# A transformer layer on eight cores: first norm by tokens, four heads to an expansion, weight conversions spread over the attention slots, section matmuls dealt by cost

## The edit

- The first norm is taken with tokens on the partitions: x is also given untransposed (xr), VectorE takes bn_stats of a tile of 128 tokens, GpSimd computes the inverse root with a power and normalises, and TensorE transposes the result 128 x 128 at a time.
- An expansion takes four heads and 1024 columns at once (16 instead of 64); its product is staged and copied to Q33 and K33 by 64 DMAs of SyncE's queue.
- In the prologue 8 groups of values are projected instead of 20; 13 follow in stage 0 and 11 in the stages after.
- The 80 conversions are no longer issued in two bursts: 10 go out in the prologue, 22 over two of every three slots of stage 0, and the other 48 at every second slot. Ring tiles are loaded by SyncE's queue instead of GpSimd's.
- The sections of the stages 1 to 3 are one list, dealt to the slots by an estimated matmul cost of each slot, without empty units. 1936 section matmuls are dealt there instead of 1872, and 776 follow after the slots instead of 752.
- ScalarE copies the up result out of PSUM, and GpSimd forms the product h and the centred residual, which VectorE did.
- The matmuls after the last slot use eight PSUM banks in turn.

```diff
--- before.py
+++ after.py
...
+STAGE0 = group("val", 1, range(8)) + group("val", 2, range(5))
+MAIN = (group("val", 2, range(5, 8)) + group("val", 3, range(2)) + group("wo", 0, range(8)) + norm2(0)
+        + group("val", 3, range(2, 8)) + gate_up(0) + group("down", 0, range(6))
+        + group("wo", 1, range(8)) + norm2(1) + group("down", 0, range(6, 8))
+        + gate_up(1) + group("down", 1, range(6))
+        + group("wo", 2, range(8)) + norm2(2) + group("down", 1, range(6, 8))
+        + gate_up(2) + group("down", 2, range(3)))
...
+def slot_cost(n):
+    c, p, i = where(n)
+    w = (512 - key_off(c, i)) / 512
+    cost = 0.84 + 3.07 * w + (0.35 if i >= 4 * c else 0)
+    for (G, k) in slot_rounds(c, p, i):
+        cost += 1.03 * round_width(G, k) / 512 + (0.35 if a_rounds(G)[k][1] == G // 8 else 0)
+    return cost
+def positions(items, lo, hi):
+    total = sum(MMS[k] for (k, _, _) in items)
+    cost = [slot_cost(n) for n in range(lo, hi)]
+    level = (total + sum(cost)) / (hi - lo)
+    out, at, acc = [], 0, 0.0
+    for x in cost:
+        acc += level - x
+        at = max(at, int(round(acc)))
+        out.append(at)
+    out[-1] = total
+    return out
+_p0 = positions(STAGE0, 0, 32)
+_p1 = positions(MAIN, 32, NSLOT)
...
+PRO = [("tr", 0, t) for t in range(4)] + [("pj", 0, n) for n in range(3)]
+for _c in range(NCH):
+    for _j in range(4):
+        PRO += [("val", 0, 4 * (_c - 2) + _j)] if _c >= 2 else []
+        PRO += [("tr", _c + 1, _j)] if _c < 3 else []
+    PRO += [("pj", _c + 1, n) for n in range(3)] if _c < 3 else []
+TURN = [6, 7, 2, 3, 0, 1, 4, 5]
+BANK_OF = {}
+_used = [0] * 8
+for _k, _key in enumerate(PRO + STAGE0 + MAIN):
+    _b = 6 + _k % 2
+    BANK_OF[_key] = (_b, _used[_b])
+    _used[_b] += 1
+_turn = TURN if (len(PRO) + len(STAGE0) + len(MAIN)) % 2 == 0 else [7, 6] + TURN[2:]
+for _k, _key in enumerate(TAIL):
+    _b = _turn[_k % 8]
+    BANK_OF[_key] = (_b, _used[_b])
+    _used[_b] += 1
...
+CONV_PRO = 10
+CONV_AT = {}
+_k = CONV_PRO
+for _n in range(NSLOT):
+    if _k < len(CONV) and (_n % 3 != 2 if _n < 32 else _n % 2 == 0):
+        CONV_AT[_n] = _k
+        _k += 1
+assert _k == len(CONV)
...
+    xt = [sb(f"xt_{i}", [128, 1024], F32, X + i * 4096) for i in range(4)]
...
+            def stage_in(n):
+                c, j = n // 4, n % 4
+                e.wait_ge(ex_mul, n + 1)
+                for hh in range(4):
+                    if j % 2 == 0:
+                        dst = Q33all[c][64 * (hh % 2):64 * (hh % 2) + 32, :]
+                        dst = dst.rearrange("q (g b s t) -> q g b s t", g=2, b=2, s=2)[:, j // 2, :, hh // 2, :]
+                    else:
+                        dst = K33all[64 * (hh % 2):64 * (hh % 2) + 32, :]
+                        dst = dst.rearrange("q (g b s t) -> q g b s t", g=2, b=2, s=2)[
+                            :, j // 2, :, hh // 2, c * 512:(c + 1) * 512]
+                    e.dma_start(out=dst, in_=stg[n % NSTG][hh * 32:(hh + 1) * 32, :].rearrange("q (b t) -> q b t", b=2)
+                                ).then_inc(kq_in[n], 16)
...
+            def load_ring(t):
+                src = CONV_NO[TILE_SRC[t]]
+                if TILE_SRC.index(TILE_SRC[t]) == t:
+                    e.wait_ge(wconv[src // CGRP], 16 * CGRP)
+                if t >= RING:
+                    e.wait_ge(tile_mm, t - RING + 1)
+                e.dma_start(out=ring[t % RING], in_=wscr[src]).then_inc(ld_ring[t % RING], 16)
...
+                for t in RING_AT[n]:
+                    load_ring(t)
...
+            def normalise1(T):
+                b = T % 4
+                e.wait_ge(p_mv, T + 1)
+                if T == 0:
+                    e.wait_ge(ld_cst, 80)
+                e.tensor_scalar(vare[b], mv[b][:, 1:2], EPS, None, ALU.add).then_inc(p_small, 1)
+                e.tensor_scalar(nmean[b], mv[b][:, 0:1], -1.0, None, ALU.mult).then_inc(p_small, 1)
+                e.wait_ge(p_small, 3 * T + 1)
+                e.tensor_tensor(rstd1[b], vare[b], cells[:, C_POW:C_POW + 1], ALU.pow).then_inc(p_small, 1)
+                e.wait_ge(p_small, 3 * T + 3)
+                if T >= 4:
+                    e.wait_ge(tr_mm, T - 3)
+                e.tensor_scalar(xn[b], xt[b], nmean[b], rstd1[b], ALU.add, ALU.mult).then_inc(p_app, 1)
...
+            for k in range(CONV_PRO):
+                e.wait_ge(ex_mul, 6 + k)
+                convert(k)
+            def centre2(c, m):
+                if m == 0:
+                    e.wait_ge(ln2_mean, c + 1)
+                if m >= 4:
+                    e.wait_ge(ln2_app, 8 * c + m - 3)
+                e.tensor_sub(cen[m % 4], res_of(c, m), mean2).then_inc(ln2_cen, 1)
+            def hidden(c, m):
+                wait_bank_read(e, ("gate", c, m))
+                wait_bank_read(e, ("up", c, m))
+                e.tensor_mul(h[m], act_g[m % 2], upc[m % 2]).then_inc(h_done, 1)
+            for n in range(NSLOT):
+                if n in CONV_AT:
+                    if n > 0:
+                        e.wait_ge(s_exp, n)
+                    convert(CONV_AT[n])
+                for (c, m) in APPLY_AT.get(n, ()):
+                    centre2(c, m)
+                for (kind, c, m) in READ_AT[n]:
+                    if kind == "up":
+                        hidden(c, m)
...
+            def fill_bank(key):
+                b, k = BANK_OF[key]
+                if k > 0:
+                    e.wait_ge(f_free[b], k)
+                elif b in (2, 3):
+                    e.wait_ge(a_red, N_A)
+                elif b in (0, 1):
+                    e.wait_ge(s_exp, NSLOT)
+                elif b in (4, 5):
+                    e.wait_ge(un_ev, 8 * NCH)
+                return bank(b)
...
+            def transposes(c, t):
+                T = 4 * c + t
+                fb = fill_bank(("tr", c, t)).bitcast(BF16)
+                e.wait_ge(p_app, T + 1)
+                for k in range(8):
+                    mm = e.transpose(fb[:, k * 128:(k + 1) * 128], xn[T % 4][:, k * 128:(k + 1) * 128], ident)
+                mm.then_inc(tr_mm, 1)
...
+            def expand(c, j):
+                n = 4 * c + j
+                if j == 0:
+                    for k in range(3):
+                        wait_bank_read(e, ("pj", c, k))
+                lhs1 = Ek1_sb if j % 2 else Eq1_sb
+                rhs2 = qk[2] if j % 2 else qk[1]
+                if n > 0:
+                    e.wait_ge(ex_copy, n)
+                for b in range(2):
+                    g = 2 * (j // 2) + b
+                    mm = e.matmul(bank(b), lhs1[:, g * 128:(g + 1) * 128], qk[0], start=True, stop=True)
+                mm.then_inc(ex1_mm, 1)
+                if n > 0:
+                    e.wait_ge(ex_mul, n)
+                for b in range(2):
+                    g = 2 * (j // 2) + b
+                    mm = e.matmul(bank(4 + b), E2_sb[:, g * 128:(g + 1) * 128], rhs2, start=True, stop=True)
+                mm.then_inc(ex2_mm, 1)
+            def value_matmuls(key):
+                _, c, u = key
...
+            def turned(c, t):
+                e.wait_ge(tr_mm, 4 * c + t + 1)
+                e.activation(xnT[c].rearrange("p (k t) -> p k t", k=8)[:, :, t * 128:(t + 1) * 128],
+                             f_bank(("tr", c, t)).bitcast(BF16).rearrange("p (k t) -> p k t", k=8),
+                             AF.Copy).then_inc(f_sem(("tr", c, t)), 1)
...
+                    e.activation(exsc[n % 2], bank(0, 2), AF.Copy).then_inc(ex_copy, 1)
+                    if c >= 2:
+                        values(0, 4 * (c - 2) + j)
+                    if c < 3:
+                        turned(c + 1, j)
+                if c < 3:
+                    for n in range(3):
...
+            def up_read(c, m):
+                key = ("up", c, m)
+                wait_tile(e, *key)
+                if 24 * c + m >= 2:
+                    e.wait_ge(h_done, 24 * c + m - 1)
+                e.activation(upc[m % 2], f_bank(key), AF.Copy, scale=63.5).then_inc(f_sem(key), 1)
...
+            def statistics(T):
+                b = T % 4
+                e.wait_ge(ld_x[b], 16 * (T // 4 + 1))
+                if T >= 4:
+                    e.wait_ge(p_app, T - 3)
+                for q in range(2):
+                    e.bn_stats(bst[b][:, 6 * q:6 * q + 6], xt[b][:, q * 512:(q + 1) * 512]).then_inc(p_bst, 1)
+                e.wait_ge(p_bst, 2 * T + 2)
+                e.bn_aggr(mv[b], bst[b]).then_inc(p_mv, 1)
...
+                    e.tensor_mul(stg[n % NSTG], exsc[n % 2], bank(4, 2)).then_inc(ex_mul, 1)
+                    if c == 1:
+                        for r in (2 * j, 2 * j + 1):
+                            reduce_round(r // 4, r % 4, na)
+                            na += 1
+                    if c < 2:
+                        statistics(8 + n)
...
-                    wait_tile(e, "up", c, m)
-                    wait_bank_read(e, ("gate", c, m))
-                    e.scalar_tensor_tensor(h[m], act_g[m % 2], 63.5, fb,
```

(71 more changed lines are left out.)

997 lines of the change are left out of this document (460 added, 537 removed).

## The computation

```python
# x: (8, 2048, 1024) float32; b = 1 on each core; H = 16 heads, R1 = 4, R2 = 8
def _layernorm(x, eps=1e-5):
    return (x - mean(x)) / sqrt(var(x) + eps)
def attn(x):
    q1, k1 = x @ Wq1.T, x @ Wk1.T          # 4 numbers a head
    q2, k2 = x @ Wq2.T, x @ Wk2.T          # 8 numbers a head
    v = x @ Wv.T                           # 64 a head
    logits = einsum(q1, k1) * einsum(q2, k2) * 32 ** -0.5   # causal
    return softmax(logits) @ v @ Wo.T + bo
def ffn(x):                                # w_gate, w_up, w_down: int32, times 1/127
    return (silu(x @ wg.T) * (x @ wu.T)) @ wd.T             # hidden 3072
x = x + attn(_layernorm(x))
x = x + ffn(_layernorm(x))
```

## Baseline

| what | value |
|---|---|
| device time, median of 3 runs | 1371.07 us (1366.48 to 1371.19) |
| the profiled execution's own time: span of its slowest core | 1355.3 us |
| PE busy in it | 1100.4 us, 81%, 5995 matmuls |
| DVE busy | 714.2 us, 53% |
| ACT busy | 496.3 us, 37% |
| POOL busy | 217.5 us, 16% |
| DMA | 144.94 MB, mean 107 GB/s |
| chain that ended last | PE 58%, DMA 14%, DVE 13%, issue 8% |

### Profiler output for the unedited kernel

One profiled execution on the slowest core, in us unless ns is written; L12 is line 12 of the kernel. 1 busy time (PEld: TensorE's weight loads), 2 busy tenths in 40 slices (PEclk: granted clock), 3 DMA queues, 4 the chain that ended last, 5 costly groups with the idle time before them and its releaser, 6 DMA issues.

```text
span 1355.3 us, 19304 instructions; the slowest of 8 cores (1326.9 to 1355.3 us)
## 1 busy us (share of the span) xinstructions
PE 1100.4 (81%) x5995; PEld 432.3 (32%) x6112; DVE 714.2 (53%) x947; ACT 496.3 (37%) x636; POOL 217.5 (16%) x409
## 2 busy tenths in 40 slices
PE   2887762267979988878888998797899989799998
PEld 0332221122323333333333333232233333333444
DVE  3656641146676556566665676575677741163331
ACT  2555331133443432244343443353455555221110
POOL 0700600000102121111111111110111111122221
PEclk9899766575869999998998999997899999999999
DMA  9999999722215443552444353321233253443444
GB/s 216 149 144 112 111 167 109 90 52 43 61 52 112 103 104 92 128 142 65 101 88 78 88 157 101 90 66 48 77 94 89 88 140 105 132 138 124 141 151 129
DMA packets 81200, 144.94 MB, mean 107 GB/s; under 512 B 32848, under 2 KB 32976, under 8 KB 80848
## 3 DMA queue, kind: packets, MB, share of 16 engines
q0 software_dynamic: 37840, 107.77, 38.5%
q1 hardware_dynamic: 43264, 35.94, 10.8%
HBM read 157.75 MB, written 29.49 MB: 138 GB/s over the span
## 4 chain that ended last, share of the span: by engine, by line
PE 58%; DMA 14%; DVE 13%; issue 8%; ACT 3%; SPq 2%; DVEq 0%; another core or an unknown queue 0%; ACTq 0%
PE ps L711 21%; PE ps L724 10%; PE ps L660 7%; PE ps L641 5%; DMA rscr<-dinv 4%; DVE mpart L905 4%; PE ps L593 4%; PE ps L689 3%; DMA rinv<-rscr 3%; DMA dcol<-un 3%; DMA mrow<-mneg 2%; PE ps L544 2%; DVE cen L988 1%; DMA cells_sb<-cells 1%; DVE xf L894 1%
## 5 line engine op out<-in xcount | busy, mean ns | idle before, releaser
L905 DVE TENSOR_REDUCE mpart<-ps 128x2 f32<-128x1024 f32 (+2 forms) x320 | 340.8, 1065 | 253.0 <-PE ps L593 150.1
L824 ACT ACTIVATE Pt<-ps 128x1024 bf16<-128x1024 f32 (+1 forms) x320 | 286.7, 896 | 474.0 <-PE ps L607 237.4
L711 PE MATMUL ps<-xn,ring 128*128 128x512 bf16 x1489 | 368.8, 385 | 34.2 <-DVE actg L993 19.8
L518 POOL DMA_DIRECT2D ring<-wscr x320 | 172.2, 539 | 1083.3 <-PE ps L711 461.5
L711 PEld LDWEIGHTS ps<-xn,ring 128*128 128x128 bf16 x1536 | 147.6, 99 | 226.4 <-issue 72.7
L724 PE MATMUL ps<-h,ring 128*128 128x512 bf16 x753 | 185.7, 391 | 7.4 <-DVE h L998 6.4
L641 PE MATMUL ps<-Q,K 33*128 33x512 bf16 (+3 forms) x640 | 121.6, 375 | 81.1 <-DMA Q<-mrow 68.5
L660 PE MATMUL ps<-Pt,VO 128*128 128x512 bf16 (+3 forms) x612 | 179.7, 374 | 4.9 <-issue 4.7
L593 PE MATMUL ps<-K,Q 33*128 33x512 bf16 (+3 forms) x640 | 121.7, 374 | 50.2 <-DVE mpart L905 49.8
L993 DVE SCALAR_TENSOR_TENSOR actg<-th,ps 128x512 f32<-128x512 f32 x96 | 65.7, 685 | 81.9 <-ACT th L856 81.2
L724 PEld LDWEIGHTS ps<-h,ring 128*128 128x128 bf16 x768 | 76.1, 101 | 100.7 <-issue 20.8
(11 more groups left out here) (70 smaller groups left out, 694.7 us busy)
## 6 DMA issues: line engine op xcount, KB each, us to landing
ring<-wscr POOLq DMA_DIRECT2D x320, 256.0 KB, 3.2
xf<-xT SPq DMA_DIRECT2D x8, 1024.0 KB, 17.5
resid<-xT SPq DMA_DIRECT2D x32, 256.0 KB, 6.7
rinv<-rscr SPq DMA_DIRECT2D x64, 128.0 KB, 4.5
out<-resid SPq DMA_DIRECT2D x32, 256.0 KB, 4.0
wscr<-wgT POOLq DMA_DIRECT2D x24, 256.0 KB, 63.4
wscr<-wuT POOLq DMA_DIRECT2D x24, 256.0 KB, 66.4
wscr<-wdT POOLq DMA_DIRECT2D x24, 256.0 KB, 68.1
```

The lines of the kernel that those rows point to most:

```text
L518: e.dma_start(out=ring[t % RING], in_=wscr[src // 2][:, src % 2, :]).then_inc(ld_ring[t % RING], 16)
L711: mm = e.matmul(fb, ring[t % RING][:, k * 128:(k + 1) * 128], xn2[k], start=(k == 0), stop=(k == 7))
L824: e.activation(Pt[n % 2].rearrange("p (a t) -> p a t", a=2)[:, :, off:512], S_PS.rearrange("p (a t) -> p a t", a=2)[:, :, off:512], AF.Exp ...
L905: e.reduce_max(mpart[G % 2].rearrange("p (a x) -> p a x", a=2)[:, :, qt * 4 + rd:qt * 4 + rd + 1], frm.rearrange("p (a t) -> p a t", a=2)[ ...
```

## Timing with the edit

The edit saved 6.6% of the run time.

The changed kernel takes 1280.03 us, median of 4 runs (1270.44 to 1285.7), against 1371.13 us (1366.48 to 1373.28) for the kernel before: a ratio of 0.934 with a 95% interval of 0.929 to 0.939, or 91 us less. In the two profiled executions the span of the slowest core, core 4 in both, fell from 1355.3 to 1284.2 us, by 71.1 us. The device time of an execution is only about 1.5 us over its slowest core's span (1285.70 to 1284.2), so the other 20 us are spread between executions: the profiled one of before was about 14 us quicker than the median, and the profiled one of after about 6 us slower. The median core tells the same: its span was 1338.9 us in the profiled execution of before and 1339.2 to 1363.3 us in six others, 1275.4 us in the profiled one of the changed kernel and 1253.3 to 1269.2 us in three others.

What follows compares the result with a forecast made beforehand. TensorE was taken to bound the middle and end, but not the first 290 us. Savings of 64 + 30 + 10 + 5 = 109 us gave 1262 us; it predicted 1260 us, between 1205 and 1320 us.

Steps and rivals of the forecast that it cites:

- a shorter prologue: Prologue: 16 expansion steps of 3.4 us instead of 64 bring the first exponential from 183.7 to near 120 us, 64 us saved.
- a shorter stage 0: Stage 0: conversions no longer stand in one queue of 80, so some 110 us become about 80 us, 30 us saved.
- a shorter middle: Middle: 64 more section matmuls add about 15 us, 25 us of TensorE's idle time come back, 10 us saved.
- the gain at the end: End: eight banks give some 5 us, the 24 more matmuls taken off; TensorE was busy 145.06 of 155 us.
- The part that was forecast: Middle: idle time of 26.0 us before gate and up could be won, as VectorE loses the h product.
- The way to a slower kernel: SyncE's queue holds up most of 32 pairs, 5 us each; slow GpSimd norms keep prologue 180 us; about 1400 us; slower 0.07.

## Looking back

### Why the prediction was right, and where a step failed

The prediction said 1260 us in a range of 1205 to 1320 us, faster with a chance of 0.90, and the kernel took 1280.03 us instead of 1371.13 us. Of its four steps, a shorter prologue and a shorter stage 0 held, a shorter middle did not, and the gain at the end was put too small.

**The main cause is the prologue**, which ends 57.5 us earlier in the median of the eight cores (187.9 to 130.4 us to the first exponential). The prediction sized this at 64 us, from 16 steps of 3.4 us instead of 64 steps. Expansions that use all 128 rows halve the copies and products on ScalarE and VectorE: 41.2 to 16.4 us and 45.8 to 19.5 us. With each expansion of the changed kernel done twice, the first exponential came 37.3 us later, 2.3 us a step, so the expansions lie on the path of the prologue. With the twelve groups of value matmuls that the change moves out put back, it came 16.2 us later; the other 41 us are, by difference, the shorter chain of expansions and norm, and how they divide between these two was not measured. The new expansions and norm need free DMA queues as well, which the prediction did not say: with the 80 conversions issued in an early burst the changed kernel reached its first exponential only at 260.0 us, and took 1329.82 us. The burst did not hurt the old prologue in this way. With 24 of its conversions instead of 80 issued there, and DMA at a share of 0.03 to 0.19 over the last 60 us of it, the kernel before still began its slots at 184.5 us.

**Stage 0** was put at 110 us before and 80 us after, 30 us saved; it took 144.5 and 122.6 us, 21.9 us saved. The mechanism was right: the small DMAs of maxima and sums are slow beside conversions. With conversions kept out of it the stage took 88.7 us in the changed kernel and 89.4 us in the kernel before. But 22 conversions beside 32 slots are still enough to slow them, a transpose of maxima taking 8.10 us with conversions issued beside it, 3.08 us just after the stage with none issued in the 10 us before, and 4.4 and 4.6 us on the chain of the kernel before with its conversions kept out. On this the Trainium skill's page "DMA: Bandwidth & Descriptors" says, in its section "Queues, rings and completion order", that each DMA engine serves in turn the queues that have work for it, a packet at a time. By that rule a conversion on GpSimd's queue slows a small DMA on SyncE's, and the 8.10 and 3.08 us agree.

**The step that failed is the middle.** The prediction added 15 us for 64 more matmuls, gave the 48 conversions moved beside stages 1 to 3 no price at all, and took 25 us back from TensorE's idle time, because VectorE would lose the product of gate and up and the dealing would be even: 10 us saved. Stages 1 to 3 took 29.5 us more in the profiled pair, 842.6 instead of 813.1 us, and 6.6 to 23.5 us more in three kernels with the same stages 1 to 3 (with the values put back, and with expansions or first norm done twice). The matmuls were not the trouble, as TensorE was busy 736 instead of 732 us there. The idle time was: TensorE's waits for VectorE and ScalarE rose from 92 to 113 us instead of falling. The part that was forecast did come, 29.0 to 14.0 us before gate and up, but the idle time before the maxima rose from 41.0 to 56.0 us and that before the scores by 22 us.

The term left out is the conversions. With none beside these stages, and everything else as in the changed kernel, they took 783.0 us, 30 us less than before; the ring loads on SyncE's queue and the 64 more matmuls are in that time, so neither made the middle long. In the kernel before, 56 conversions moved beside stage 1 made it 291.7 instead of 232.4 us. In both, VectorE stood at a division whose inverse sums had not come back by DMA: 74.2 us of such waits in the changed kernel against 34.7 us before, and 59.6 against 3.1 us in stage 1 of the kernel before with its late conversions. VectorE works in order, so the maxima and the gated activations behind the division came late, and TensorE with them. With the divisions alone placed two slots later, those waits fell to 40.4 us, TensorE's from 113 to 88 us, and the ratio to the kernel before fell from 0.934 (0.929 to 0.939) to 0.914 (0.903 to 0.925). So the divisions' place can account for some 20 us of the 37 to 60 us that the conversions cost there; through what the rest goes was not separated. Besides, the waits of the scores for exponentials are some 10 us longer in all kernels with the new stages, with or without conversions, and the prediction had no term for ScalarE's new copy of the up result; whether that copy is the cause is not shown.

How much the middle lost against the kernel before stays uncertain: its one profiled execution was about 14 us quicker than its median. That it saved 10 us is not seen in any profile.

**The end** was put at 5 us and gave 13.6 us, with 24 more matmuls in it. The term was mis-sized because it was taken from the last 155 us, where TensorE was busy 145, and not from the whole of the end: the kernel before lost 8.7 us in its first part, waiting for a bank to be emptied before the output projection, and with eight banks that wait is 0.1 us. The added matmuls cost no time there: TensorE was busy 171 us with them and 172 us without, at a granted clock of 0.99 instead of 0.96.

**The way to a slower kernel** was a SyncE queue that holds up each pair by 5 us at the same time as a GpSimd norm of the old prologue's length. By its own terms, 60 us of prologue and 5 us at 17 to 32 of the pairs on top of 1262 us, it comes to 1407 to 1482 us and not to about 1400. The norm is not slow: done twice, it cost 14.6 us. The small DMAs are on the path, in stage 0 and by the late inverse sums, but ring loads in the same queue did no visible harm: with the conversions gone from the stages, stages 0 to 3 took 872 us against 958 us before.

The forecast of 109 us saved stands against 91 us between the medians of the timed executions. The parts above add up to 63.5 us, since they are of one profiled execution of each kernel and of the median core: the slowest core lost 71 us there, and the profiled execution of before was about 14 us quicker than the median, that of after 6 us slower. Against these 63.5 us the forecast is 46 us too large: 40 us by the middle and 15 us by prologue and stage 0, less 9 us by the end. That it stands only 18 us over the timed medians is not to the credit of its steps, since no profile shows where an average execution has its time.

### What to carry to other kernels

Fill the rows: a VectorE product on 64 partitions of 512 elements took 680 ns here and one on 128 partitions took 684 ns, so partitions left empty cost their full time, and an expansion packed full does twice the work in a copy or product. Background traffic has to be placed where nothing small waits for DMA, since its price moves with it: here 70 of the 80 conversions cost 130 us in the prologue, or 34 us in stage 0 and 37 to 60 us behind it. Give it a term of its own in the forecast wherever it goes. Where an in-order engine divides by something that returns through DRAM, place that division by the slowest return seen, since whatever stands behind it waits as well. And take more than one profile before a stage is compared: the same stages 1 to 3 took 819.7 to 842.6 us.

### What the runs showed of the hardware that was not expected

GpSimd's product of two 128x512 float32 tiles took 1268 ns in the mean of 96, where VectorE's of the same size had taken 684 ns with one input in PSUM; its one-input pass over 128x1024, float32 to bf16, took 1197 ns, less for twice the columns. The Trainium skill's page "GPSIMD Engine Reference" puts GpSimd at about half of VectorE's speed for two inputs and at roughly line rate for one, in its section "Engine selection". The 1268 ns against 684 ns, a factor of 1.9, agree with the first. For one input no run has the same operation on both engines: the 1197 ns are near VectorE's 1221 ns for a product of 1024 columns with one input in PSUM, but VectorE also cast 128x2048 from float32 to bf16 in 1224 ns, twice the columns in that time.

VectorE's own times did not change beside GpSimd's new work: the gated activation took 685 ns before and 687 ns after.

A staging copy of 64 KB from SBUF to SBUF landed in a median of 4.8 to 5.2 us where conversions were spread, and in 37.6 to 39.2 us beside the burst.
